# Folded attention weights: staging buffers of the second fold moved into the sweep's buffers, its loads issued earlier

### What does this kernel compute?

```python
def attn(h, Wq, bq, Wk, bk, Wv, bv, Wfq, bfq, Wfk, bfk):      # h = layernorm(x), 1024 wide
    q = softmax((h @ Wq.T + bq) @ Wfq.T + bfq, axis=-1)
    k = softmax((h @ Wk.T + bk) @ Wfk.T + bfk, axis=-1)
    v = h @ Wv.T + bv
    q, k, v = split(q), split(k), split(v)                    # 16 heads of 64
    scores = einsum('bhsd,bhtd->bhst', q, k)
    probs = scores / sum(scores, axis=-1, keepdims=True)
    return einsum('bhst,bhtd->bhsd', probs, v)

x = x + attn(layernorm(x), ...)                               # 4 x 4096 x 1024
# ffn: act_quant to 8 bits, weight_quant to -1, 0, 1; inner width 4096
x = x + ffn(layernorm(x), w_gate, w_up, w_down)
```

### What was edited?

The four buffers of the weight quantization are allocated at the start instead of after the fold. The query side's staging uses `pwq` and `ppb`, the key side's the two halves of `pchunk` seen as bfloat16, so the two sides no longer share memory. The load of `wk` goes third in GpSimd's queue, ahead of `wfk` and `wv`, and neither it nor the transposes of `wfkT` wait for `vQrows`. The transposes stay in the order `wfqT`, `wvT`, `wfkT`. The readers of the bias rows get a wait for the last bias load (`vGbias`). `pchunk` is first written by the quantization after `vRows`, as before.

```diff
--- before.py
+++ after.py
@@ -205,16 +205,29 @@
            for i in range(3)]
     pbtr = st_base.enter_context(nc.psum_tensor("pbtr", [128, D], BF16))
 
+    pchunk = sb(st_sweep, "pchunk", [128, 8 * D], F32)
+    pp_buf = sb(st_sweep, "pp", [128, 4 * D], F32)
+    pwq = sb(st_sweep, "pwq", [128, 8 * D], BF16)
+    ppb = sb(st_sweep, "ppb", [128, 8 * D], BF16)
+
     vIb = dma("sync", "dX", lambda e: e.dma_start(identb[...], id_b.ap()))
     vIf = dma("sync", "dX", lambda e: e.dma_start(identf[...], id_f.ap()))
 
-    wq_nat = sb(st_preq, "wq_nat", [128, CH * D], BF16)
-    wfqT = sb(st_preq, "wfqT", [128, CH * D], BF16)
+    wq_nat = pwq
+    wfqT = ppb
+    _pck = pchunk[...].bitcast(BF16)
+    wk_nat = _pck[:, 0:CH * D]
+    wfkT = _pck[:, CH * D:2 * CH * D]
     vGq = dma("gpsimd", "dGC", lambda e: e.dma_start(
         wq_nat[...].rearrange("p (c i) -> p c i", i=D),
         wf["wq"].ap().rearrange("(c p) i -> p c i", p=128)))
     vGn = {}
-    for n in ("wfq", "wfk", "wv"):
+    vGn["wfq"] = dma("gpsimd", "dGC",
+                     lambda e: e.dma_start(s_nat["wfq"].ap(), wf["wfq"].ap()))
+    vGk = dma("gpsimd", "dGC", lambda e: e.dma_start(
+        wk_nat.rearrange("p (c i) -> p c i", i=D),
+        wf["wk"].ap().rearrange("(c p) i -> p c i", p=128)))
+    for n in ("wfk", "wv"):
         vGn[n] = dma("gpsimd", "dGC",
                      lambda e, n=n: e.dma_start(s_nat[n].ap(), wf[n].ap()))
     vGbq = dma("gpsimd", "dGC", lambda e: e.dma_start(
@@ -223,8 +236,9 @@
     vGbk = dma("gpsimd", "dGC", lambda e: e.dma_start(
         bk_col[...], bin_["bk"].ap().rearrange("(c p) -> p c", p=128),
         allow_slow_non_contiguous=True))
+    vGbias = None
     for n in ("bfq", "bfk", "bv"):
-        dma("gpsimd", "dGC", lambda e, n=n: e.dma_start(
+        vGbias = dma("gpsimd", "dGC", lambda e, n=n: e.dma_start(
             rows[0:1, ROW[n]:ROW[n] + D],
             bin_[n].ap().rearrange("(a d) -> a d", a=1)))
     p.op("gpsimd", lambda e: e.memset(ones_row[...], 1.0), (), "cGP", 1)
@@ -287,7 +301,8 @@
             vlast = pe(lambda e, h=h, brow_off=brow_off: e.matmul(
                 pbV[0:1, 512 * h:512 * h + 512], ones_row[0:1, 0:1],
                 rows[0:1, brow_off + 512 * h: brow_off + 512 * h + 512],
-                start=False, stop=True), inc=(h == 1))
+                start=False, stop=True),
+                waits=[("dGC", vGbias)], inc=(h == 1))
         row_ev.append(dv(lambda e, dst_off=dst_off: e.tensor_copy(
             rows[0:1, dst_off:dst_off + D], pbV[0:1, :]), waits=[("cPE", vlast)]))
 
@@ -295,30 +310,24 @@
     emit_sum_row(wcqT, ROW["wcqs"], [("cDV", vCq)])
     emit_bias_row(bq_col, wfqT, ROW["bfq"], ROW["bfq"], [])
     vQrows = row_ev[-1]
-    st_preq.close()
-    wk_nat = sb(st_prek, "wk_nat", [128, CH * D], BF16)
-    wfkT = sb(st_prek, "wfkT", [128, CH * D], BF16)
-    vGk = dma("gpsimd", "dGC", lambda e: e.dma_start(
-        wk_nat[...].rearrange("p (c i) -> p c i", i=D),
-        wf["wk"].ap().rearrange("(c p) i -> p c i", p=128)),
-        waits=[("cDV", vQrows)])
     last = None
     for c in range(CH):
         last = dma("scalar", "dWL", lambda e, c=c: e.dma_start(
             wfkT[:, c * D:(c + 1) * D],
             s_nat["wfk"].ap()[:, c * 128:(c + 1) * 128], transpose=True),
-            waits=[("dGC", vGn["wfk"]), ("cDV", vQrows)])
+            waits=[("dGC", vGn["wfk"])])
     vWT["wfk"] = last
     vCk = emit_combine(wk_nat, wfkT, wckT, vGk, vWT["wfk"], row_ev[-1])
     emit_sum_row(wckT, ROW["wcks"], [("cDV", vCk)])
     emit_sum_row(wvT, ROW["wvs"], [("dWL", vWT["wv"])])
     emit_bias_row(bk_col, wfkT, ROW["bfk"], ROW["bfk"], [])
     dma("sync", "dX", lambda e: e.dma_start(
-        rows2[0:1, :], rows[0:1, 0:3 * D]), waits=[("cDV", row_ev[-1])])
+        rows2[0:1, :], rows[0:1, 0:3 * D]),
+        waits=[("cDV", row_ev[-1]), ("dGC", vGbias)])
     vRows2 = dma("sync", "dX", lambda e: e.dma_start(
-        rows2[1:2, :], rows[0:1, 3 * D:6 * D]), waits=[("cDV", row_ev[-1])])
+        rows2[1:2, :], rows[0:1, 3 * D:6 * D]),
+        waits=[("cDV", row_ev[-1]), ("dGC", vGbias)])
     vRows = row_ev[-1]
-    st_prek.close()
     dbg_store("rows", rows[...], [("cDV", vRows)])
     dbg_store("wcqT", wcqT[...], [("cDV", vCq)])
 
@@ -379,10 +388,6 @@
             waits=[("cPE", vTr)])
         stats_marks[t] = (vSq, vR)
 
-    pchunk = sb(st_sweep, "pchunk", [128, 8 * D], F32)
-    pp_buf = sb(st_sweep, "pp", [128, 4 * D], F32)
-    pwq = sb(st_sweep, "pwq", [128, 8 * D], BF16)
-    ppb = sb(st_sweep, "ppb", [128, 8 * D], BF16)
     UPW = CHI // 4
     prep_chunks = []
     for wi, wdram in enumerate((wg_f, wu_f)):
```

### What did one profiled run look like?

The page is one execution under the profiler, slowest core; times in us unless marked ns, Lnnn a source line. Parts: engine busy times, 40 slices in busy tenths (PEclk is TensorE's granted clock), DMA queues, the critical chain, the costliest instruction groups (busy, mean ns, idle before and its releaser), DMA issues.

```text
span 2111.8 us, 17600 instructions; the slowest of 8 cores (2101.0 to 2111.8 us)
## 1 busy us (share of the span) xinstructions
PE 1311.6 (62%) x5801; PEld 555.9 (26%) x5801; DVE 706.4 (33%) x1339; ACT 682.9 (32%) x641; POOL 203.4 (10%) x44
## 2 busy tenths in 40 slices
PE   0062566777766444454541577878878878149999
PEld 0020222223222111121210233333333333014444
DVE  0020233333334444444441244545545544001111
ACT  0000014434324566653011155565465564100000
POOL 0100000000002555554000000000000000000000
PEclk9995977778767666666765798998989989559999
DMA  8714026666633767765029612112112121556654
GB/s 106 100 36 79 20 95 199 199 203 210 211 130 109 234 242 243 251 243 181 20 53 199 132 46 90 45 50 86 45 56 80 46 61 35 121 108 160 160 149 120
DMA packets 309194, 261.32 MB, mean 124 GB/s; under 512 B 262704, under 2 KB 262832, under 8 KB 305840
## 3 DMA queue, kind: packets, MB, share of 16 engines
q10 hardware_dynamic: 144384, 132.13, 22.9%
q1 hardware_dynamic: 160224, 117.56, 18.3%
q0 software_dynamic: 4496, 10.50, 3.9%
HBM read 159.50 MB, written 69.21 MB: 108 GB/s over the span
## 4 chain that ended last, share of the span: by engine, by line
PE 44%; ACT 12%; DMA 11%; DVE 11%; ACTq 7%; DVEq 6%; issue 4%; SPq 4%; POOL 0%; POOLq 0%
PE pbA L1027 9%; PE pbV L1036 8%; ACTq L68 6%; DVEq L68 6%; PE pbA L557 6%; PE pbV L1184 5%; PE pbA L1184 5%; PE pbV L557 3%; PE pbA L252 3%; DMA wdT<-s_dq 3%; DMA wfqT<-s_wfq 3%; ACT tq L1080 3%; ACT hqb L1084 2%; SPq L825 2%; ACT pwq L510 2%
## 5 line engine op out<-in xcount | busy, mean ns | idle before, releaser
L1027 PE MATMUL pbA<-wgT,aq2T 128*128 128x512 bf16 x1024 | 269.2, 409 | 149.1 <-ACT silu_b L1042 96.6
L1036 PE MATMUL pbV<-wuT,aq2T 128*128 128x512 bf16 x1024 | 252.6, 390 | 37.2 <-DMA wuT<-s_uq 37.2
L523 POOL TENSOR_TENSOR pwq<-ppb,pwq 128x4096 bf16<-128x4096 bf16 x24 | 189.8, 7930 | 540.3 <-ACT pwq L510 540.3
L1050 DVE SCALAR_TENSOR_TENSOR hmid<-pbV,smal,silu_b 128x512 f32<-128x512 f32 x128 | 96.1, 751 | 340.1 <-ACT silu_b L1042 211.4
L557 PE MATMUL pbA<-wckT,xrT 128*128 128x512 bf16 x512 | 180.8, 517 | 30.6 <-DVE xrT L622 30.6
L1027 PEld LDWEIGHTS pbA<-wgT,aq2T 128*128 128x128 bf16 x1024 | 102.7, 102 | 289.6 <-issue 188.1
L1184 PE MATMUL pbA<-wdT,hqT 128*128 128x512 bf16 x512 | 124.9, 395 | 73.1 <-DMA wdT<-s_dq 73.1
L1036 PEld LDWEIGHTS pbV<-wuT,aq2T 128*128 128x128 bf16 x1024 | 103.1, 101 | 171.1 <-issue 59.3
L1042 ACT ACTIVATE silu_b<-pbA,smal 128x512 f32<-128x512 f32 x128 | 87.9, 687 | 143.4 <-PE pbA L1027 72.0
L557 PE MATMUL pbV<-wvT,xrT 128*128 128x512 bf16 x512 | 121.6, 380 | 0.0
L1184 PE MATMUL pbV<-wdT,hqT 128*128 128x512 bf16 x512 | 111.8, 379 | 0.0
(11 more groups left out here) (132 smaller groups left out, 1325.2 us busy)
## 6 DMA issues: line engine op xcount, KB each, us to landing
pchunk<-wg ACTq DMA_DIRECT2D x16, 2048.0 KB, 13.3
pchunk<-wu ACTq DMA_DIRECT2D x16, 2048.0 KB, 12.6
pchunk<-wd ACTq DMA_DIRECT2D x16, 2048.0 KB, 12.7
xt_buf<-x_own SPq DMA_DIRECT2D x32, 512.0 KB, 4.6
s_hq<-hqb SPq DMA_DIRECT2D x16, 1024.0 KB, 6.6
xt_buf<-x_oth SPq DMA_DIRECT2D x16, 512.0 KB, 9.8
s_gq<-pwq SPq DMA_DIRECT2D x8, 1024.0 KB, 9.9
s_uq<-pwq SPq DMA_DIRECT2D x8, 1024.0 KB, 12.5
```

Source lines behind the costliest of these rows:

```text
L523: vW = p.op("gpsimd", lambda e, SGP=SGP, PWQ=PWQ: e.tensor_tensor(PWQ, SGP, PWQ, op=ALU.add), [("cAC", prep2_ac[k])], "cGP", 1)
L1027: vG = pe(lambda e, c=c, oc=oc, gp=gp, s=s: e.matmul(gp[:, 0:512], aq2T[:, s * D + c * 128:s * D + (c + 1) * 128], wgT[:, c * DI + 512 * o ...
L1036: vU = pe(lambda e, c=c, oc=oc, up_=up_, s=s: e.matmul(up_[:, 0:512], aq2T[:, s * D + c * 128:s * D + (c + 1) * 128], wuT[:, c * DI + 512 ...
L1050: e.scalar_tensor_tensor(hmid[:, oc * 512:(oc + 1) * 512], up_[:, 0:512], smal[:, sm + 6:sm + 7], silu_b[:, ss * 512:(ss + 1) * 512], op0= ...
```

### How long did it take before?

| | us |
|---|---|
| time, median of 2 runs (lowest to highest) | 2113.02 (2112.45 to 2113.59) |
| the profiled execution's own time | 2113.37 |
| its span on the slowest core (range of the 8 cores) | 2111.8 (2101.0 to 2111.8) |
| the first matmul of the fold starts | 101.99 |
| the fold's last row of biases leaves VectorE | 254.56 |
| TensorE busy, 0 to 318 us | 116.8 |
| TensorE busy, whole span | 1311.6 |

### Did it help?

The edit saved 0.97% of the run time.

| | before | changed |
|---|---|---|
| time, median (number of executions, lowest to highest), us | 2113.47 (15; 2106.80 to 2163.58) | 2087.11 (16; 2085.20 to 2129.56) |
| the profiled execution's own time, us | 2113.37 | 2085.42 |
| its span, slowest core (range of the cores), us | 2111.8 (2101.0 to 2111.8) | 2083.9 (2070.4 to 2083.9) |

The ratio of the times is 0.9903, with a 95% interval from 0.9872 to 0.9934: the kernel is faster, by 14 to 27 us. The medians lie 26.4 us apart; the ratio gives less, and its interval is wide, because a few of the executions of the changed kernel that it counts, up to 2113.94 us, had one die at a lower clock, while 11 of the 16 lie between 2085.2 and 2089.1 us.

What follows compares the result with a forecast made beforehand. The prediction took the serial first 255 us as the bound: key fold 22 us earlier plus 3 of pace, 25, a little more for faster transposes, so 2113 - 27 = 2086 us, 8 times in 10 between 2074 and 2100.

Steps and rivals of the forecast that it cites:

- The bound: Before the key fold: at most 41.3 us of TensorE's idling plus 2.8 us of slow first group, 44.1 us, can go.
- The delay of the query fold: Transposes of `wfqT`: a third cast load beside them delays their end, and the query fold, by about 15 us, to 117.
- What the key fold waits for: Before the key fold: query side occupies TensorE to 170 us, transposes run to 173; start near 173 instead of 195.2.
- The condition for more: Start of the query fold: a gain over 2% (42 us), chance 0.10, would need `wfqT` to arrive undelayed.
- The full pace of the first group: Key fold's first group: 3.61 us instead of 6.45, counted as 3 us of the 25 gained.
- The rest moves as a block: After the serial first 255 us: nothing of the sweep starts before, so a shorter fold should shift the rest.
- The clock as the way to the other side: Gate and up: granted clock falls from 0.82 to 0.72, 73 us more, 2159 us; slower by over 2% had chance 0.04.
- The size: Whole kernel: 27 us less, 2113 to 2086 us; within 2% had chance 0.86.

### Why was the prediction right?

**Main cause.** The kernel was faster because the eight transposes of `wfkT`, the transposed weight that the key fold reads, no longer wait for the query fold: they end while TensorE is still busy with it or up to 4.4 us later, and TensorE's pause before the key fold fell from 41.31 to 4.41 us on the slowest core. The runs bear this out: with that wait alone put back, the kernel took 1.0018 (1.0000 to 1.0036) of the time before, no gain, while with the load of `wk` alone put back behind the query fold it kept a ratio of 0.9883 (0.9861 to 0.9904). The changed kernel itself has 0.9903 (0.9872 to 0.9934). The prediction did not separate the two waits that the change takes away. By these runs the earlier load of `wk` earns nothing by itself, and with the transposes free nothing that a ratio shows, though the key fold starts 4.3 us later in the mean without it.

**The bound, right.** The prediction took as the most that could be gained TensorE's pause of 41.3 us before the key fold and 2.8 us of slow first group, and did not take it for the gain. The pause for the transposes fell to 4.41 us on the slowest core, and on three cores TensorE no longer waited for them.

**The delay of the query fold, right.** It said that a third cast load (GpSimd's loads that convert float32 to bfloat16) beside the transposes of `wfqT`, the weight of the query fold, would let one or two of them through and delay them by about 15 us. On every core two passed. In the mean of the cores the query fold starts at 114.7 us instead of 100.3, 14.4 us later. With the load of `wk` put elsewhere, behind the query fold or last among the cast loads, it started at 102.9 and 103.9 us: it is this load, where the change put it, that delays it.

**What the key fold waits for, right.** The prediction set 56 us of transposes, 16 of 3.5 us, against 53.4 us of TensorE after `wfqT` arrives, and so had the key fold start near 173 us. (The 3.5 us were read a little high: the row's 24.67 us hold seven steps and the last issue of 1.18 us, so 3.36 us each.) On the slowest core it started at 172.48 us; there the 16 transposes ran from 115.95 to 172.2 us, 56.3 us. The two are so near each other that the cores differ: where the medians for a transpose were 3.1 and 3.3 us (core 4) TensorE was the later one, where they were 3.4 and 3.5 us (core 3) the transposes were. The mean start is 169.8 us, 24.7 us earlier than before. That 24 transposes in single file bound the gain is shown with the load of `wk` last among the cast loads: with the transposes of `wvT` also behind those of `wfkT` the key fold started at 156.9 us in the mean, without a pause, and the ratio was 0.9806 (0.9782 to 0.9830), against 0.9899 (0.9847 to 0.9951) with the old order.

**The condition for more, half of it.** The prediction said that a gain over 2% would need `wfqT` to arrive undelayed. That is not enough: with the load last the query fold started at 103.9 us, 3.6 us later than before the change, and the ratio was still 0.9899, since the load then slowed the transposes of `wvT`. Only the new order of the transposes as well brought 1.9%.

**The full pace of the first group, wrong on five cores.** The prediction added 2.8 us, since the key fold would start "at full pace". Its own figures left a pause of 3 us, and a pause of 4.4 us was enough: on the slowest core the granted clock went from 1.00 to 0.50, TensorE's lower level of 1.2 GHz, and the first group took 6.20 us, so the term was worth 0.25 us (6.45 - 6.20). On cores 1, 4 and 6, which did not wait for a transpose, no matmul of the key fold took longer than 0.38 us, and the term was there in full. In the mean of the cores it came to 0.8 us: the key fold starts 24.7 us earlier and ends 25.5 us earlier.

**The rest moves as a block, right.** The fold is done 25.5 us earlier in the mean, gate and up start 27.5 us earlier, the spans end 28.4 us earlier. Of the extra 2.9 us no single stage shows more than 1.3; it lies outside what the fold explains and stays open.

**The clock as the way to the other side, not seen.** The prediction's strongest rival was that the granted clock would fall later, to 0.72 in the gate and up stage, for 73 us. In that stage the granted clock was 0.82 before and after, with TensorE busy 528 us of 800 before and 529 after (each on the slowest core).

**The size, in part luck.** The prediction said 27 us; the medians lie 26.4 us apart, and the ratio with its interval gives 14 to 27 us. Its terms came to 25 us, and 2 more were added for faster transposes without being worked out. Measured in the mean, the start of the key fold gave 24.7 us where 22 were forecast, its pace 0.8 where 3 were, and 2.9 us came later, from where no term lay.

### What carries over to other kernels?

When a wait is taken away by giving work buffers of its own, ask what else stands in that work's queue: here taking the wait away brought the gain, but 24 transposes in single file set how large it was. Once the load of `wk` stood last, putting the transposes that are needed last at the end was worth another 0.9% (0.9899 to 0.9806). A load moved ahead is not free when the transfers beside it are on the path: the cast load of 18 us that left one end of the path delayed the other by 14 us. And a pause that is shortened but not closed can still cost the clock.

### What did the hardware show that I had not expected?

While the packets of a cast load are under way, at most about one packet of the transposes passes for each of them. In the changed kernel the two transposes beside the load of `wk` into SBUF took 5.68 and 13.43 us on the slowest core, those beside the loads into the DRAM scratch 19.76 and 20.09 us, against some 3.4 us undisturbed. Taking 3.4 us off for each transpose, I estimate the loss at 11.7 to 13.0 us (eight cores) for the load into SBUF and 14.7 to 18.2 us for each load into DRAM. How many transposes pass beside a load does not follow from where it writes: in the kernel before, two passed beside the load of `wfk` into DRAM (15.86 and 7.26 us on its slowest core), and with the load of `wk` last, one transpose of 16.2 to 18.9 us stood beside this load into SBUF on three cores.

The view of the DMA queues (queue, kind: packets, MB, share of 16 engines; q0 is the load, q10 the transposes) gives the sizes of the packets. First the changed kernel's slowest core, from 42 to 59 us beside the load of `wk` into SBUF, then from 61 to 79 us beside the load of `wfk` into the DRAM scratch:

```profile
q0 software_dynamic: 1039, 2.10, 75.0%
...
q0 software_dynamic: 80, 2.10, 83.6%
```

Both loads move 2.10 MB, the one in 1039 packets of 2 kB, the other in 80 packets of 26 kB in the mean. A transpose moves about 1024 packets of 250 bytes. Both windows also hold the end of the load, when the transposes run alone (beside the load into DRAM 958 of their 1006 packets pass after 77 us), so what passes beside a load has to be read in its midst. First the load into DRAM, from 65 to 77 us on the same core, then the load into SBUF on core 0 of the kernel with this load last, from 108 to 120 us:

```profile
q0 software_dynamic: 48, 1.57, 87.6%
q10 hardware_dynamic: 48, 0.01, 0.7%
...
q0 software_dynamic: 834, 1.71, 93.7%
q10 hardware_dynamic: 800, 0.20, 14.3%
```

In these stretches about one packet of the transposes passes for each packet of the load, whatever its length. Beside packets of 33 kB (1.57 MB in 48) a transpose of 1024 packets hardly moves until the load is done; beside packets of 2 kB most of one passes in 12 us. It can be fewer: on the changed kernel's slowest core 341 passed beside 740 of the load into SBUF, from 46 to 56 us. The loads themselves hardly suffer: 18.1 us for `wk` beside the transposes and 18.1 us for `wq` ahead of them.

The Trainium skill, page "DMA: Bandwidth & Descriptors", section "SWDGE vs HWDGE vs iDMA", says that DMAs issued from GpSimd and those from ScalarE feed different queues inside each DMA engine, that the engine takes these in turn, and that it switches only at the end of a packet. The counts of 48 beside 48 and 800 beside 834 agree with that, while 341 beside 740 is fewer than a strict turn would give. No load with other packets was tried, and no run here shows whether a packet that the profile counts is what the page means by one.
